# Adding beta to the kept rows inside the aggregation loop of a GNN and mixture-of-experts kernel, and loading the last stage's first rows in 14 pieces

## The chip, the cores and the metric

The kernel runs on one core of a Trainium2 chip. The metric is the device time of one execution in microseconds (us); lower is better. The time before is the median of three runs.

## What is computed

There are 6250 nodes with 256 features each and 200,000 edges. Two blocks follow each other, each with a residual connection:

```python
x = x + gnn(layernorm(x))            # gnn: (sum over edges + itself) @ W1 + b1, @ W2 + b2
# the experts, on layernorm(x):
gate_logits = x @ gate_w + gate_b
topk_vals, topk_idx = jax.lax.top_k(gate_logits, 2)      # 16 experts
moe = softmax-weighted sum of the two experts' outputs   # relu(x @ w1 + b1) @ w2 + b2
y = x + moe
out = (y - mu) / jnp.sqrt(var + 1e-5) * gamma + beta
x = x_before_this_block + out
```

The last line is what this change is about. The result is `x + (normalised y) * gamma + beta`, so the sum `x + beta` can be made long before `y` exists. The kernel makes it, puts it aside in DRAM (`xb_d`), and reads it back in the last stage.

## The kernel before, in words

The nodes are cut into NT = 49 tiles of 128 rows. The work is written out by hand for each engine, and the engines wait for each other by semaphores only. Each engine, and each engine's DMA queue, goes through its program in order, so what stands behind a wait also waits. Almost all of SBUF is one array, `arena`, which several stages use one after the other. The stages are:

1. The edges are sorted on VectorE, and `y = layernorm(x) @ W1 @ W2` is made and stored to `y_d`.
2. Aggregation. One pass over 49 tiles; a loop `Fori(0, X)` with three tiles in its body (TU = 3), and one last tile. For each tile VectorE makes one-hot matrices (`onehots`, L743). TensorE multiplies them into a count matrix (`build`, L1266), ScalarE copies it to fp16 (L1106), and TensorE multiplies it with the rows of `y` (`dense`, L1276). GpSimd fetches the tile's sorted keys with an indirect DMA (L365) and adds the tile's own row of `y` to `x_sb` (four instructions, L370 to L377, on the rows `nat` that SyncE loads in `own_tile`, L465). VectorE then adds TensorE's result to `x_sb` in two steps (`add_rows`, L755 and L757) and takes statistics (L760). After L757 the tile of `x_sb` has its final value; this is counted by `s_x1`. GpSimd may run ahead of this: it is held back only by `s_wT`, the transposition of earlier keys on TensorE (L1259). Between its row loads SyncE also loads the experts' weights (L473) from which ScalarE takes norms.
3. Gate and routing. ScalarE makes `yn`, the normalised rows (L1132, counted by `s_yn`). TensorE and VectorE compute the gate's logits for all tiles. VectorE then picks two experts for each row (`top_k` as a chain of full-size instructions, L819 to L825, twice), ranks the rows by expert and makes the lists `token` and `target`. At the same time GpSimd waits for the last `yn` and then adds `beta` to all 49 tiles of `x_sb` in a loop (L386, `s_xb`). SyncE stores `yn` whole (L502) and then `x_sb` whole (L504, `s_parked`).
4. Weights. Each expert's weights are loaded and split into two fp16 halves by ScalarE (L1151) and VectorE (L926). The halves lie over `x_sb` and `yn`. ScalarE therefore waits for `s_parked` first.
5. Experts. The sorted rows are cut in NCH = 113 chunks. For each chunk `j` TensorE transposes the gathered rows (`chunk_T`, L1364), and does `up` (L1377) and `down` (L1389). SyncE copies the first weights of the chunk's expert into one of four buffers (L535, 512 KB), four chunks ahead, and loads the two biases (L540, L543). At chunk 12 (`j == 3 * UR`) SyncE also calls `reload(0)` (L521), which loads the first seven tiles of `yn_d` and of `xb_d` for the last stage, 896 KB each. GpSimd gathers rows (L393) and scatters results (L406).
6. Last stage. In seven groups of seven tiles (GR = 7) the experts' results are loaded and mixed with `yn`, normalised, multiplied with `gamma`, and the row of `x + beta` is added. SyncE loads `yn_d` and `xb_d` of a group with `reload(g)`.

Of the kernel before, what the change touches and what calls it, by code (L numbers as in the profile page):

```python
# [5 lines left out]
def prog(nc, x, src, dst, W1, b1, W2, b2, gate_w, gate_b, ew1, eb1, ew2, eb2, gamma, beta, out, keys_d, y_d, o_d, xb_d, yn_d):  # L6
# [6 lines left out]
    DS = bass.ds  # L13
# [4 lines left out]
    NP = 128  # L18
# [36 lines left out]
    with ctx:  # L55
# [151 lines left out]
        def take(*shape, dt=fp32):  # L207
# [24 lines left out]
        bet = carve(F, NP)  # L232
# [50 lines left out]
        s_eb = sem("s_eb")  # L283
        s_sum, s_bound, s_root, s_scales = (sem(n) for n in ("s_sum", "s_bound", "s_root", "s_scales"))
        s_stg = [sem(f"s_stg{u}") for u in range(8)]
        s_whi, s_wlo, s_parked = sem("s_whi"), sem("s_wlo"), sem("s_parked")
# [5 lines left out]
        s_sqr, s_y, s_v3, s_std3, s_sh3, s_norm, s_fin, s_xb = (  # L292
            sem(n) for n in ("s_sqr", "s_y", "s_v3", "s_std3", "s_sh3", "s_norm", "s_fin", "s_xb"))
# [24 lines left out]
        def _(pool):  # L318
# [107 lines left out]
        def _(sp):  # L426
# [17 lines left out]
            sp.dma_start(eb1q[:, :], eb1.rearrange("e (c n) -> (e c) n", c=128 // X)).then_inc(s_eb1, 16)  # L444
            sp.wait_ge(s_z, 2)
# [20 lines left out]

            def tiles_of(r):
                with sp.Fori(0, X) as e:
                    for u in range(TU):
                        own_tile(r, e * TU + u, u)  # L470
                    for a, w in enumerate((ew1, ew2)):
                        sp.wait_ge(s_sq, (r * X + e) * 2 + a + 1)
                        sp.dma_start(wld[a], w[DS(e, 1), :, :].rearrange("e (p c) n -> p (e c n)", p=128)  # L473
                                     ).then_inc(s_wld[a], 16)
                sp.wait_ge(s_self, r * NT + NT)
                sp.dma_start(nat[:, 0, :], y_d[(NT - 1) * NP:NT * NP, :]).then_inc(s_nat[0], 16)

# [21 lines left out]
            sp.dma_start(bet[:, :], beta.rearrange("(a n) -> a n", a=1).to_broadcast([NP, F])).then_inc(s_gam, 16)  # L499
            sp.dma_start(b1r, eb1.rearrange("e (a n) -> (e a) n", a=HA)).then_inc(s_b1r, 16)  # L500
            sp.wait_ge(s_yn, NT)
# [27 lines left out]
            sp.wait_ge(s_parked, 16)  # L529
            for j in range(NCH):  # L530
                this = expert(words, j, nc.sync)
                if j >= UR:
                    if j >= 2 * UR:
                        sp.wait_ge(s_l1, 2 * HA + (j - UR + 1) * HA)
                    sp.dma_start(ups[j % UR], wts[:, DS(this, 1), 0:2 * UPS].rearrange("p e n -> p (e n)")).then_inc(s_ups[j % UR], 16)  # L535
                if j == 3 * UR:
                    reload(0)
                if j >= WB:
                    sp.wait_ge(s_hh, 2 * (j - WB + 1))
                sp.dma_start(b1s[:, j % WB, :], b1T[:, DS(this * HA, HA)]).then_inc(s_bias[j % WB], 16)  # L540
                if j >= WB:
                    sp.wait_ge(s_eo, j - WB + 1 + LR)
                sp.dma_start(wb2[j % WB], eb2[DS(this, 1), :].to_broadcast([128, F])).then_inc(s_bias[j % WB], 16)  # L543
# [20 lines left out]
        def _(dve):  # L564
# [273 lines left out]
            dve.wait_ge(s_rank, 1)  # L838
            link(V.tensor_copy(total.rearrange("p e k -> p (e k)").rearrange("p (b n) -> p b n", b=4), ps[0:NP, 4:8, 0:KT * X // 4]))
# [111 lines left out]
            def result(j, u, turn):  # L951
                dve.wait_ge(s_ffn, j + 1 + 2)
                dve.wait_ge(s_bias[j % WB], j // WB * 32 + 32)
                if not (isinstance(turn, int) and turn == 0):
                    dve.wait_ge(s_store[u], turn * 16)
                V.scalar_tensor_tensor(eo[:, u, :], ps[:, 4 + u % 2, F:2 * F], back[:, 1:2], wb2[j % WB],
                                       ALU.mult, ALU.add).then_inc(s_eb, 1)
                dve.wait_ge(s_eb, j + 1)
                V.scalar_tensor_tensor(eo[:, u, :], ps[:, 4 + u % 2, 0:F], back[:, 1:2], eo[:, u, :],  # L959
                                       ALU.mult, ALU.add).then_inc(s_eo, 1)  # L960
# [13 lines left out]
            def mix(g):  # L974

                cols = slice(g * GR, (g + 1) * GR)
                dve.wait_ge(s_back[g % 4], g // 4 * 32 + 32)
# [21 lines left out]
            def finish(g, a, b, n):  # L999
                dve.wait_ge(s_norm, g * GR + b)  # L1000
                these = own[g][0][:, a:b, :]
                V.tensor_tensor(these, these, gam[:, :].rearrange("p (t f) -> p t f", t=1).to_broadcast([NP, b - a, F]),
                                ALU.mult).then_inc(s_sh3, 1)
                dve.wait_ge(s_sh3, n + 1)
                V.tensor_tensor(these, these, own[g][1][:, a:b, :], ALU.add).then_inc(s_fin, 1)

            for g in range(NT // GR):
                mix(g)
                if g:
                    finish(g - 1, 0, GR, g - 1)  # L1010
                root(g)
            finish(NT // GR - 1, 0, 4, NT // GR - 1)
            finish(NT // GR - 1, 4, GR, NT // GR)
# [4 lines left out]
        def _(act):  # L1018
# [126 lines left out]
            act.wait_ge(s_parked, 16)  # L1145
# [285 lines left out]
```

## Time and profile before

| | before |
|---|---|
| median of 3 runs | 1543.11 us (1541.82 to 1544.47) |
| the profiled execution's own time | 1547.51 us |
| its span, first to last instruction | 1545.8 us |
| granted TensorE clock, mean | 0.891 of full speed |
| busy: TensorE matmul, VectorE, ScalarE, GpSimd | 76%, 78%, 64%, 39% of the span |
| HBM | 101 GB/s over the span |

The share of an engine is a mean over stages which have different limits, so it doesn't say what a change in one stage is worth. The span runs from the first to the last instruction. The execution's own time is 1.71 us longer. The rows below tell which stage waits for what. Times in them are in us from the start of the span unless marked ns.

### The profile page before, as it was taken

Reading aid. Unit: us, or ns where it says so; the run is one execution under the profiler, and the core shown is the slowest. Engines: PE = TensorE matmul, PEld = TensorE weight load, DVE = VectorE, ACT = ScalarE, POOL = GpSimd, SP = SyncE. Lnnn points to the kernel's source line nnn. Section 1 sums busy time; section 2 is a strip of 40 time slices with the busy share of each in tenths; the row PEclk is TensorE's granted clock in tenths of the full one; section 3 lists DMA queues with packets and bytes.
Section 4 is the critical chain, followed back from the end, with each engine's and each line's share of the span. In section 5 each row is a group of like instructions: output and inputs, shape, how many; then the busy total and the mean of one; then the engine's idle time right before and its main releaser. Section 6 shows DMA issues by size and latency. Waiting matters only on the chain.

```text
span 1545.8 us, 31973 instructions
## 1 busy us (share of the span) xinstructions
PE 1172.7 (76%) x9909; PEld 778.4 (50%) x9909; DVE 1204.4 (78%) x2024; ACT 995.4 (64%) x2086; POOL 600.4 (39%) x561
## 2 busy tenths in 40 slices
PE   3048309999999999999999999303289999999300
PEld 2035205555555555555555557302278888888200
DVE  7999978777777767777776655889778888888497
ACT  5747866666666666666666667007668888888365
POOL 2000018444334433444443201701067777777310
PEclk9579759999999999999999999757599999999755
DMA  8012351110111111011111100637799999999797
GB/s 239 0 35 82 111 172 40 40 42 28 41 40 41 42 40 41 18 42 40 41 29 40 33 0 26 210 107 250 245 330 313 324 324 319 318 321 322 233 365 257
DMA packets 144024, 214.10 MB, mean 139 GB/s; under 512 B 29812, under 2 KB 110219, under 8 KB 143828
## 3 DMA queue, kind: packets, MB, share of 16 engines
q1 hardware_dynamic: 126666, 166.02, 32.4%
q0 software_dynamic: 15936, 45.91, 9.5%
q10 hardware_dynamic: 1330, 1.05, 0.4%
q8 instruction: 45, 0.74, 0.2%
q14 instruction: 47, 0.39, 0.1%
HBM read 114.07 MB, written 41.46 MB: 101 GB/s over the span
## 4 chain that ended last, share of the span: by engine, by line
PE 58%; DVE 23%; ACT 7%; DMA 6%; SPq 3%; issue 2%; POOL 0%; ACTq 0%; DVEq 0%; POOLq 0%
PE ps L1276 36%; PE ps L1266 9%; PE ps L1377 5%; PE ps L1389 5%; ACT arena L1162 4%; DVE keys L667 4%; DVE keys L666 4%; DMA arena<-xb_d 2%; ACT arena L1166 1%; DVE keys L820 1%; DVE arena L949 1%; PE ps L1313 1%; DVE arena L693 1%; DVE stats L642 1%; ACT arena L1151 1%
## 5 line engine op out<-in xcount | busy, mean ns | idle before, releaser
L1276 PE MATMUL ps<-arena 128*128 128x512 f16 x2548 | 654.4, 379 | 0.0
L1106 ACT ACTIVATE arena<-ps 128x512 f16<-128x512 f32 x637 | 379.8, 597 | 233.6 <-PE ps L1266 230.8
L743 DVE TENSOR_TENSOR arena<-kp,arena 128x1664 f16<-128x1664 f16 x196 | 225.2, 1149 | 121.0 <-PE ps L1266 65.4
L1276 PEld LDWEIGHTS ps<-arena 128*128 128x128 f16 x2548 | 222.7, 98 | 151.4 <-issue 0.8
L1266 PEld LDWEIGHTS ps<-arena 128*128 128x128 f16 x2548 | 195.8, 98 | 146.1 <-DVE arena L743 4.1
L1266 PE MATMUL ps<-arena 128*128 128x128 f16 x2548 | 246.5, 219 | 3.9 <-DVE arena L743 3.9
L743 DVE TENSOR_TENSOR arena<-listed,arena 128x1664 f16<-128x1664 f16 x196 | 231.5, 1181 | 0.0
L1162 ACT ACTIVATE arena<-ps,b1s,back 128x128 f32<-128x128 f32 x452 | 180.5, 449 | 64.6 <-DVE arena L949 43.0
L393 POOL DMA_INDIRECT xr<-yn_d,token x113 | 131.7, 1166 | 138.9 <-DVE target L920 71.5
L1377 PE MATMUL ps<-arena,keys 128*128 128x128 f16 x2616 | 165.1, 220 | 4.7 <-DMA keys<-arena 4.6
L1389 PE MATMUL ps<-arena 128*128 x904 | 165.7, 326 | 0.7 <-DVE arena L949 0.4
L1377 PEld LDWEIGHTS ps<-arena,keys 128*128 128x128 f16 x2616 | 155.5, 98 | 5.9 <-issue 4.8
L949 DVE TENSOR_TENSOR arena<-arena 128x256 f16<-128x256 f32 x226 | 95.2, 421 | 56.5 <-ACT arena L1166 55.6
L406 POOL DMA_INDIRECT o_d<-arena,target x113 | 112.0, 991 | 67.6 <-DVE arena L959 64.0
L365 POOL DMA_INDIRECT arena<-keys_d,idx x49 | 53.4, 1090 | 193.0 <-PE ps L1259 183.9
L370 POOL TENSOR_TENSOR small<-arena 128x256 f32<-128x256 f16 x49 | 54.8, 1118 | 149.4 <-DMA arena<-y_d 148.5
L1389 PEld LDWEIGHTS ps<-arena 128*128 128x128 f16 x904 | 83.6, 98 | 45.7 <-issue 2.1
L1166 ACT ACTIVATE arena<-arena 128x256 f16<-128x256 f32 x226 | 94.2, 417 | 7.2
L375 POOL TENSOR_SCALAR small<-small,scale 128x256 f32<-128x256 f32 x49 | 88.7, 1810 | 10.1 <-POOL small L372 10.1
L1030 ACT ACTIVATE arena<-arena,thr 104x1924 f16<-104x1924 int32 x49 | 92.3, 1885 | 0.0
L353 POOL DMA_DIRECT2D keys_d<-keys x1 | 0.7, 727 | 209.2 <-DVE bit L579 209.2
L755 DVE SCALAR_TENSOR_TENSOR arena<-ps,scale,arena 128x256 f32 (+1 forms) x49 | 23.7, 483 | 72.5 <-PE ps L1276 72.5
(267 smaller groups left out, 1590.6 us busy)
## 6 DMA issues: line engine op xcount, KB each, us to landing
keys<-arena SPq DMA_DIRECT2D x109, 512.0 KB
keys<-in_L_ffn_w_dram SPq DMA_DIRECT2D x44, 512.0 KB, 3.7
arena<-in_L_ffn_b_dram SPq DMA_DIRECT2D x113, 128.0 KB
arena<-y_d SPq DMA_DIRECT2D x101, 128.0 KB, 2.4
arena<-in_L_ffn_w_dram SPq DMA_DIRECT2D x16, 512.0 KB, 10.1
y_d<-arena SPq DMA_DIRECT2D x49, 128.0 KB, 1.8
yn_d<-arena SPq DMA_DIRECT2D x1, 6272.0 KB, 20.2
xb_d<-arena SPq DMA_DIRECT2D x1, 6272.0 KB, 19.9
```

What stands on the lines that cost most here:

```text
L393: nc.gpsimd.indirect_dma_start(out=xr[:, j % XR, :], out_offset=None, in_=yn_d, in_offset=bass.IndirectOffsetOnAxis(ap=token[:, j:j + 1], ...
L406: nc.gpsimd.indirect_dma_start(out=o_d, out_offset=bass.IndirectOffsetOnAxis(ap=target[:, j:j + 1], axis=0), in_=eo[:, j % LR, :], in_offs ...
L743: last = V.tensor_tensor(hot[:, part, :].rearrange("p g (v w) -> p g v w", w=4), values.rearrange("p (g v w) -> p g v w", g=1, w=4).to_bro ...
L949: V.tensor_tensor(hT[:, u, 1, part], hs[:, u, part], hT[:, u, 0, part], ALU.subtract).then_inc(s_hl, 1)
L1030: A.activation(junk[:, S % 2, :], srcs, ACT.Sign, bias=thr[0:R, S:S + 1], scale=2.0, accum_out=sums[:, S:S + 1]).then_inc(s_sign, 1)
L1106: A.activation(aT[:, g, :], ps[:, (u * NG + g) % 3, :], ACT.Copy).then_inc(s_at, 1)
L1162: A.activation(hs[:, j % 2, a * 128:(a + 1) * 128], ps[:, 2 + 4 * (j % 2) + m, (a % 2) * 128:(a % 2 + 1) * 128], ACT.Relu, bias=b1s[:, j % ...
L1166: A.activation(hT[:, j % 2, 0, part], hs[:, j % 2, part], ACT.Copy).then_inc(s_hh, 1)
L1266: last = T.matmul(ps[:, (u * NG + g) % 3, j * 128:(j + 1) * 128], ohk[:, g * 4 + j, :], ohs[:, g * 4 + j, :], start=True, stop=True)
L1276: last = T.matmul(ps[:, 3 + u, :], aT[:, g, j * 128:(j + 1) * 128], yk[:, g * 4 + j, :], start=g == j == 0, stop=g == NG - 1 and j == 3)
L1377: last = T.matmul(ps[:, 2 + 4 * u + m // 2, (m % 2) * 128:(m % 2 + 1) * 128], held_[:, w * UPS + a * EH + m * 128:w * UPS + a * EH + (m + ...
L1389: last = T.matmul(ps[:, 4 + u, F:2 * F] if h else ps[:, 4 + u, :], hT[:, u, h, m * 128:(m + 1) * 128], both[:, 0:F] if h else both, start= ...
```

## The change

- GpSimd no longer adds `beta` after the aggregation. Inside the aggregation loop, at the end of its work for tile S, it waits until tile S-2 is final (`s_x1`) and writes `x + beta` for it into one of the first three slots of `xr`, a tile buffer that is unused at this time. It first waits until the slot's earlier content has been stored.
- SyncE stores each such tile from its queue, three tiles late (`park`), between its loads of own rows and weights. The one large store of `x_sb` is gone. So is ScalarE's wait for it, which now is a wait for `s_xb`.
- `beta` is loaded at the start of the kernel into a free part of `listed`. VectorE waits for `s_xb` before it writes over that part.
- The seven tiles of `yn_d` and the seven of `xb_d` for the first group of the last stage are loaded in 14 transfers of one tile (128 KB) each, one for each chunk from 12 to 25, in place of two transfers of 896 KB at chunk 12.
- Two semaphores are replaced by VectorE's general one (`link`). This keeps the same instructions and the same waits.

```diff
@@ gpsimd, before and inside the aggregation loop
+            pool.wait_ge(s_gam, 16)
+            for u in range(TU):
+                pool.sem_inc(s_parked[u], 16)
+
+            def with_beta(r, S):
+                pool.wait_ge(s_x1, r * NT + S + 1 + TU)
+                pool.wait_ge(s_parked[S % TU], (r * turns(S % TU) + S // TU) * 16 + 16)
+                apart(pool)
+                P.tensor_tensor(xr[:, S % TU, :], x_sb[:, S, :], bet, ALU.add).then_inc(s_xb, 1)
+
             with pool.Fori(0, rounds) as r:
...
                     P.tensor_tensor(x_sb[:, S, :], x_sb[:, S, :], tmp[0], ALU.add).then_inc(s_self, 1)
+                    if S >= 2:
+                        with_beta(r, S - 2)
+                with_beta(r, NT - 2)
+                with_beta(r, NT - 1)
...
-            pool.wait_ge(s_gam, 32)
-            pool.wait_ge(s_yn, NT)
-            with pool.Fori(0, NT) as t:
-                nc.gpsimd.tensor_tensor(x_sb[:, DS(t, 1), :].rearrange("p a f -> p (a f)"),
-                                        x_sb[:, DS(t, 1), :].rearrange("p a f -> p (a f)"), bet[:, :], ALU.add
-                                        ).then_inc(s_xb, 1)
@@ sync
+            def park(r, S, u):
+                sp.wait_ge(s_xb, r * NT + S + 1)
+                sp.dma_start(xb_d[DS(S * NP, NP), :], xr[:, u, :]).then_inc(s_parked[u], 16)
+
+            def three_tiles(r, e, parks):
+                for u in range(TU):
+                    own_tile(r, e * TU + u, u)
+                    if parks:
+                        park(r, (e - 1) * TU + u, u)
+                for a, w in enumerate((ew1, ew2)):
+                    sp.wait_ge(s_sq, (r * X + e) * 2 + a + 1)
+                    sp.dma_start(wld[a], w[DS(e, 1), :, :].rearrange("e (p c) n -> p (e c n)", p=128)
+                                 ).then_inc(s_wld[a], 16)
+
             def tiles_of(r):
...
+                three_tiles(r, 0, False)
+                with sp.Fori(1, X) as e:
+                    three_tiles(r, e, True)
...
-            sp.wait_ge(s_xb, NT)
-            sp.dma_start(xb_d.rearrange("(t p) f -> p t f", p=NP), x_sb).then_inc(s_parked, 16)
...
-                if j == 3 * UR:
-                    reload(0)
+                if 0 <= j - 3 * UR < 2 * GR:
+                    k, t = divmod(j - 3 * UR, GR)
+                    sp.dma_start(own[0][k][:, t, :], (yn_d, xb_d)[k][t * NP:(t + 1) * NP, :]).then_inc(s_back[0], 16)
@@ vector, ahead of L839
+            dve.wait_ge(s_xb, rounds * NT)
@@ scalar, ahead of L1146
-            act.wait_ge(s_parked, 16)
+            act.wait_ge(s_xb, rounds * NT)
```

## Rows read from the trace of the kernel before

**Rows 1.** Busy time by engine in one stretch of the aggregation (busy us, count).

```profile
core 0: us, PE busy (x) PEld busy (x) DVE busy (x) ACT busy (x) POOL busy (x), PEclk, DMA share, GB/s
240.00:925.00 685.00, 685.00 (x5058) 391.41 (x5057) 492.50 (x529) 443.57 (x879) 284.85 (x235) 1.00 0.12 35
```

**Rows 2.** The chain that ended last, from 925 to 1160 us (start, us, what).

```profile
981.62 16.88 DVE keys L820
...
1144.52 10.09 DMA keys<-arena
```

**Rows 3.** VectorE's instructions in order of time, around the first choice of experts.

```profile
980.62 0.97 DVE L819 TENSOR_REDUCE small<-arena 128x49 f32<-128x784 f32 x1
981.62 16.86 DVE L820 TENSOR_TENSOR keys<-arena,small 128x784 f32<-128x784 f32 x1
...
1006.09 1.60 DVE L820 TENSOR_TENSOR keys<-arena,small 128x784 f32<-128x784 f32 x1
```

**Rows 4.** GpSimd's instructions in order of time, from 925 us on.

```profile
932.59 2.19 POOL L381 IOTA arena<- 1x1808 f32 x1 [55.41 <-DVE arena L757]
963.55 33.47 POOL L386 TENSOR_TENSOR arena<-arena 128x256 f32 x49 [28.78 <-ACT arena L1132]
```

**Rows 5.** VectorE at the end of the aggregation, in order of time.

```profile
934.09 0.73 DVE L784 TENSOR_SCALAR kp<-kp,state 128x128 uint16<-128x128 uint16 x1
```

**Rows 6.** Groups of GpSimd instructions in the aggregation (busy us, mean ns, idle before).

```profile
L377 POOL TENSOR_TENSOR arena<-arena,small 128x256 f32<-128x256 f32 x49 | 42.7, 872 | 4.1
```

**Rows 7.** VectorE over one tile of the aggregation, in order of time.

```profile
505.48 0.48 DVE L755 SCALAR_TENSOR_TENSOR arena<-ps,scale,arena 128x256 f32 x1 [1.29 <-PE ps L1276]
506.00 0.48 DVE L757 SCALAR_TENSOR_TENSOR arena<-ps,scale,arena 128x256 f32 x1
...
508.18 1.02 DVE L743 TENSOR_TENSOR arena<-kp,arena 128x1664 f16<-128x1664 f16 x1 [1.03 <-ACT arena L1099]
...
519.70 0.48 DVE L755 SCALAR_TENSOR_TENSOR arena<-ps,scale,arena 128x256 f32 x1 [1.29 <-PE ps L1276]
```

**Rows 8.** GpSimd at the same tile, in order of time.

```profile
507.28 1.03 POOL L365 DMA_INDIRECT arena<-keys_d,idx  x1 [6.43 <-PE ps L1259]
```

**Rows 9.** DMA issues in the aggregation (count, KB each, median us to landing).

```profile
arena<-y_d SPq DMA_DIRECT2D x49, 128.0 KB, 3.1
arena<-keys_d,idx POOLq DMA_INDIRECT x49, 2.7
```

**Rows 10.** TensorE in the expert stage around chunk 12, in order of time.

```profile
1132.41 0.38 PE L1364 MATMUL ps<-ident,xr 128*128 128x128 f32 x2
...
1138.13 0.38 PE L1364 MATMUL ps<-ident,xr 128*128 128x128 f32 x2
...
1154.74 2.72 PE L1377 MATMUL ps<-arena,keys 128*128 128x128 f16 x24 [4.59 <-DMA keys<-arena]
...
1158.70 0.38 PE L1364 MATMUL ps<-ident,xr 128*128 128x128 f32 x2
```

**Rows 11.** SyncE's DMA queue at the same place, in order of time.

```profile
1138.51 0.59 SPq L521 DMA_DIRECT2D listed<-yn_d  x1
1139.14 1.51 SPq L521 DMA_DIRECT2D listed<-xb_d  x1
1140.79 2.72 SPq L540 DMA_DIRECT2D b1s<-arena  x1
...
1144.52 0.59 SPq L535 DMA_DIRECT2D keys<-arena  x1
...
1146.80 1.18 SPq L535 DMA_DIRECT2D keys<-arena  x1
```

**Rows 12.** Busy time by engine in two stretches of the expert stage.

```profile
1141.00:1155.00 14.00, 9.37 (x108) 7.49 (x107) 7.95 (x20) 7.34 (x20) 7.94 (x8) 0.97 1.04 377
1160.00:1270.00 110.00, 110.00 (x1308) 91.53 (x1306) 91.66 (x231) 90.18 (x232) 83.31 (x77) 1.00 0.95 320
```

**Rows 13.** The two large loads of chunk 12 (KB each, median us to landing).

```profile
listed<-yn_d SPq DMA_DIRECT2D x1, 896.0 KB, 9.7
listed<-xb_d SPq DMA_DIRECT2D x1, 896.0 KB, 13.4
```

More of the change, by code:

```diff
@@ L231, in prog @@
         gam = carve(F, NP)
-        bet = carve(F, NP)
+        bet = listed[0:NP, 3456:3456 + F]
         GB = (0, 1, 4, 5, 6)
@@ L281, in prog @@
             sem(n) for n in ("s_ct", "s_xh", "s_xl", "s_l1", "s_hs", "s_hh", "s_hl", "s_ffn", "s_eo"))
-        s_eb = sem("s_eb")
         s_sum, s_bound, s_root, s_scales = (sem(n) for n in ("s_sum", "s_bound", "s_root", "s_scales"))
         s_stg = [sem(f"s_stg{u}") for u in range(8)]
-        s_whi, s_wlo, s_parked = sem("s_whi"), sem("s_wlo"), sem("s_parked")
+        s_whi, s_wlo = sem("s_whi"), sem("s_wlo")
+        s_parked = [sem(f"s_parked{u}") for u in range(TU)]
         s_back = [sem(f"s_back{u}") for u in range(4)]
@@ L291, in prog @@
         s_ob = [[sem(f"s_ob{h}{k}") for k in range(2)] for h in range(2)]
-        s_sqr, s_y, s_v3, s_std3, s_sh3, s_norm, s_fin, s_xb = (
-            sem(n) for n in ("s_sqr", "s_y", "s_v3", "s_std3", "s_sh3", "s_norm", "s_fin", "s_xb"))
+        s_sqr, s_y, s_v3, s_std3, s_norm, s_fin, s_xb = (
+            sem(n) for n in ("s_sqr", "s_y", "s_v3", "s_std3", "s_norm", "s_fin", "s_xb"))
         block = ctx.enter_context(nc.Block())
@@ L444, in _ @@
             sp.dma_start(eb1q[:, :], eb1.rearrange("e (c n) -> (e c) n", c=128 // X)).then_inc(s_eb1, 16)
+            sp.dma_start(bet, beta.rearrange("(a n) -> a n", a=1).to_broadcast([NP, F])).then_inc(s_gam, 16)
             sp.wait_ge(s_z, 2)
@@ L465, in own_tile @@
                 sp.dma_start(nat[:, u, :], y_d[DS(S * NP, NP), :]).then_inc(s_nat[u], 16)
-            def tiles_of(r):
[L468 to L474, printed above, removed]
+            def park(r, S, u):
[10 more added lines that the diff above has]
+                                 ).then_inc(s_wld[a], 16)
+            def tiles_of(r):
+                three_tiles(r, 0, False)
+                with sp.Fori(1, X) as e:
+                    three_tiles(r, e, True)
                 sp.wait_ge(s_self, r * NT + NT)
                 sp.dma_start(nat[:, 0, :], y_d[(NT - 1) * NP:NT * NP, :]).then_inc(s_nat[0], 16)
+                for u in range(TU):
+                    park(r, NT - 1 - TU + u, u)
+                park(r, NT - 1, 0)
             sp.wait_ge(s_first, 1)
@@ L498, in _ @@
             sp.dma_start(gam[:, :], gamma.rearrange("(a n) -> a n", a=1).to_broadcast([NP, F])).then_inc(s_gam, 16)
-            sp.dma_start(bet[:, :], beta.rearrange("(a n) -> a n", a=1).to_broadcast([NP, F])).then_inc(s_gam, 16)
             sp.dma_start(b1r, eb1.rearrange("e (a n) -> (e a) n", a=HA)).then_inc(s_b1r, 16)
+            for u in range(TU):
+                sp.wait_ge(s_parked[u], rounds * (16 * turns(u)) + 16)
             sp.wait_ge(s_yn, NT)
             sp.dma_start(yn_d.rearrange("(t p) f -> p t f", p=NP), yn).then_inc(s_ynd, 16)
-            sp.wait_ge(s_xb, NT)
-            sp.dma_start(xb_d.rearrange("(t p) f -> p t f", p=NP), x_sb).then_inc(s_parked, 16)
             sp.wait_ge(s_erow, 1)
@@ L528, in _ @@
             sp.wait_ge(s_wlo, X)
-            sp.wait_ge(s_parked, 16)
             for j in range(NCH):
@@ L838, in _ @@
             dve.wait_ge(s_rank, 1)
+            dve.wait_ge(s_xb, rounds * NT)
+            apart(dve)
             link(V.tensor_copy(total.rearrange("p e k -> p (e k)").rearrange("p (b n) -> p b n", b=4), ps[0:NP, 4:8, 0:KT * X // 4]))
@@ L955, in result @@
                     dve.wait_ge(s_store[u], turn * 16)
-                V.scalar_tensor_tensor(eo[:, u, :], ps[:, 4 + u % 2, F:2 * F], back[:, 1:2], wb2[j % WB],
-                                       ALU.mult, ALU.add).then_inc(s_eb, 1)
-                dve.wait_ge(s_eb, j + 1)
+                link(V.scalar_tensor_tensor(eo[:, u, :], ps[:, 4 + u % 2, F:2 * F], back[:, 1:2], wb2[j % WB],
+                                            ALU.mult, ALU.add))
                 V.scalar_tensor_tensor(eo[:, u, :], ps[:, 4 + u % 2, 0:F], back[:, 1:2], eo[:, u, :],
@@ L976, in mix @@
                 cols = slice(g * GR, (g + 1) * GR)
-                dve.wait_ge(s_back[g % 4], g // 4 * 32 + 32)
+                dve.wait_ge(s_back[g % 4], g // 4 * 32 + 32 + (2 * GR - 2) * 16 * (g % 4 == 0))
                 landed = g // 2 * 16 + (32 if g == NT // GR - 1 else 16)
@@ L997, in root, with finish @@
                 V.tensor_tensor(mean[:, cols], shift[:, cols], rstd[:, cols], ALU.mult).then_inc(s_v3, 1)
-            def finish(g, a, b, n):
+            def finish(g, a, b):
                 dve.wait_ge(s_norm, g * GR + b)
                 these = own[g][0][:, a:b, :]
-                V.tensor_tensor(these, these, gam[:, :].rearrange("p (t f) -> p t f", t=1).to_broadcast([NP, b - a, F]),
-                                ALU.mult).then_inc(s_sh3, 1)
-                dve.wait_ge(s_sh3, n + 1)
+                link(V.tensor_tensor(these, these, gam[:, :].rearrange("p (t f) -> p t f", t=1).to_broadcast([NP, b - a, F]), ALU.mult))
                 V.tensor_tensor(these, these, own[g][1][:, a:b, :], ALU.add).then_inc(s_fin, 1)
@@ L1009, in _ @@
                 if g:
-                    finish(g - 1, 0, GR, g - 1)
+                    finish(g - 1, 0, GR)
                 root(g)
-            finish(NT // GR - 1, 0, 4, NT // GR - 1)
-            finish(NT // GR - 1, 4, GR, NT // GR)
+            finish(NT // GR - 1, 0, 4)
+            finish(NT // GR - 1, 4, GR)
         @block.scalar
```

## The prediction, made before the change was run

> **What bounds the kernel now.** I read the chain that ended last first, then the order of time on each engine wherever that chain showed a long single piece, then the busy time by stage, and the DMA queue last.
>
> In the aggregation TensorE is busy for 685.00 of 685.00 us, while VectorE is busy for 492.50 and GpSimd for 284.85 [rows 1]. A tile takes 519.70 - 505.48 = 14.22 us [rows 7]. So per tile VectorE has 14.22 x (1 - 492.50/685) = 4.0 us to spare and GpSimd 8.3 us. What the change adds here costs nothing unless it makes TensorE wait.
>
> Between the aggregation and the weights the chain is VectorE's alone. One piece of it stands out: the first L820 takes 16.88 us [rows 2]. The same instruction on the same shape takes 1.60 us the second time [rows 3]. GpSimd's loop of 49 additions runs without a gap from 963.55 to 963.55 + 33.47 = 997.02 us [rows 4], and the long L820 ends at 981.62 + 16.86 = 998.48, which is 1.46 us after it. So I read the 16.86 us as waiting for GpSimd's loop, followed by 1.6 us of work. L819 before it, with one SBUF input, takes 0.97 us in the middle of the same loop; L820 reads two. The Trainium skill ("SBUF — State Buffer", Who interferes with whom) has it that a VectorE instruction with two SBUF inputs and a GpSimd instruction that reads SBUF exclude each other for a whole instruction. By that rule, too, the wait would be gone with the loop.
>
> In the expert stage TensorE is again busy throughout, 110.00 of 110.00 us [rows 12], with 2.86 us for each chunk ((1138.13 - 1132.41)/2, rows 10). Its one large hole follows the two loads of chunk 12. The weights copy issued at 1144.52 takes 10.09 us to land and is on the chain [rows 2]. TensorE idles 4.59 us for it and then does its 24 matmuls in 2.72 us [rows 10]. From 1138.13 to 1158.70 there are five chunks, 20.57 us for 14.30: 6.27 us lost in all [rows 10].
>
> **The change part by part.**
>
> *The loop L386 is taken away.* The first L820 falls from 16.86 to 1.60 us: **-15.26 us** [rows 3]. Every step behind it on VectorE is linked to it, and SyncE's weight loads, TensorE's table and ScalarE's split follow from VectorE's results, so I move all of them by the whole amount. What could become late next is the store of yn, but it was issued when the last yn was made and is not moved by L820; the store of x_sb, which came behind it and lay under VectorE's chain, falls out.
>
> *49 additions inside the aggregation.* The nearest rows are L377, the same shape in this stage, with 872 ns, and the loop itself with 33.47/49 = 683 ns [rows 4, 6]: 33 to 43 us of GpSimd, or 0.9 of the 8.3 us per tile. VectorE can lose as much once per tile to a collision. The addition for a tile starts when L757 ends (506.48), and ends near 507.4, while VectorE does its statistics and then sits idle until 508.18 [rows 7]. And VectorE has 4.0 us to spare. Cost: 0 (bounds 0 and, with no cover at all, 43).
>
> *The new wait on GpSimd.* Behind the addition for tile S-2 stands the key fetch for tile S+1. It used to be fetched three tiles ahead, and is now fetched about 2.1 us after the end of tile S-2. It takes 1.03 + 2.7 us [rows 8, 9] and TensorE wants it 1.8 us into tile S: GpSimd's old release by TensorE's key transposition came at 507.28, that is 1.8 us after VectorE takes up the finished tile at 505.48. So 14.2 + 1.8 - 2.1 - 3.7 = 10.2 us remain. Cost: 0. GpSimd's four instructions for tile S+1 then end some 8 us after tile S-2, far ahead of VectorE's use of them.
>
> *The stores and waits on SyncE.* Between SyncE's row loads now stand 49 stores of 128 KB and 49 waits for the addition. A row load for tile S comes behind the store of tile S-4 at the latest, so it is issued about 2 us after tile S-4 ends and lands 3.1 us later [rows 9]. GpSimd wants it a tile later: 9 us to spare. The weights for the norms are loaded up to 7 us later than now, and ScalarE wants them in the middle of the next but one tile, over 14 us later. The DMA engines are 12% busy here [rows 1]. Cost: 0.
>
> *The end of the aggregation.* Here nothing covers. GpSimd does the last addition between L757 and the iota L381. L784, a step of VectorE's chain, ends at 934.82, just when the iota ends (932.59 + 2.19 = 934.78), though it handles only 128 two-byte elements per partition [rows 4, 5]. I read this as the same exclusion. The iota now starts one addition later, so L784 ends later by 0.7 to 0.9: **+0.75 us** (bounds 0 and 0.9).
>
> *14 transfers in place of two.* Steady traffic is 320 GB/s; one more tile per chunk adds 131,072 bytes in 2.86 us, 46 GB/s, and makes 366 GB/s for 14 chunks. Right after the two large loads the queues carried 377 GB/s for 14 us [rows 12]. So the demand fits with 3% to spare, if the mix moves as well in small pieces. The other end: no room above 320 GB/s, and each tile costs 131,072/320,000 = 0.41 us, 5.7 us in all. The second limit is SyncE itself. With nothing to wait for, one chunk's issues took 1146.80 - 1144.52 = 2.28 us; one more issue is 0.59 us and a gap of 0.16 [rows 11], 3.03 us against 2.86, so SyncE may lag 14 x 0.17 = 2.4 us in the end, of a lead of four chunks. Before, the harm came from 4.9 us of traffic (1.835 MB at 377 GB/s) in front of one copy, with issues that lasted 1.51 and 2.72 us [rows 11] and landings of 9.7 and 13.4 us [rows 13]. I keep 1.0 us of the 6.27 (bounds 0 and 5.7), near the lower end because 377 is a measured rate with the same kinds of transfers in the queue: **-5.3 us**.
>
> A rule of the Trainium skill speaks against this part: "DMA: Bandwidth & Descriptors" (Measured) advises batches of at least 1 MiB, and gives 64 KB transfers 138 GB/s against 341 at 1 MB. By that rule, as an estimate, 1.835 MB would take up to 13.3 us in place of 5.4 at the larger size, and the stretch would gain nothing. The rows show that 128 KB bias loads in every chunk live with a total of 320 GB/s, since many transfers are under way at once.
>
> *The rest* (link for two semaphores, beta loaded early, VectorE's and ScalarE's waits for the additions, which end near 934 us): the same waits or waits long met. Cost: 0. The last stage is untouched.
>
> **The sum.** -15.26 + 0.75 - 5.3 = -19.8 us. Against the profiled execution: 1547.51 - 19.8 = 1527.7. That execution lay 4.40 us above the median of the runs; I carry the difference over to the median: 1543.11 - 19.8 = **1523.3 us**, 1.3% faster.
>
> **The rivals.**
>
> *A. The pieces don't help.* One more issue and one more tile per chunk keep SyncE or the queues behind for 14 chunks, TensorE waits in small parts, 5.7 us in all or as much as before. For it: the queues are already 95% busy at 320 GB/s [rows 12]. Against it: 377 GB/s. The time is 1543.11 - 15.26 + 0.75 - 0 to 0.6 = 1528.3 on average. The skill's rule on batches leads to this case. Chance 0.16.
>
> *B. L820 was not waiting for the loop*, but for instance for the large store of yn beside it. Then the 15.26 us stay: 1543.11 + 0.75 - 5.3 = 1538.6. Against it: its end fits the loop's end within 0.14 us of its own duration. Chance 0.04.
>
> *C. Slower: GpSimd's wait reaches TensorE.* The key fetch stands behind an addition that waits for VectorE, which waits for TensorE. If the fetch came more than 10.2 us later than I reckon, each tile would be longer by the rest. The gain of 19.8 us is used up at 19.8/49 = 0.40 us per tile. At 1 us per tile it would be 1543.11 - 19.8 + 49 = 1572. Against it: the 10.2 us. Chance 0.05.
>
> *D. In part*: aggregation longer by 0.05 to 0.3 us a tile through VectorE's collisions, 1526 to 1538. Chance 0.07.
>
> **How the numbers follow.** My forecast has 0.68. Its own range is 1519.5 (no stall left, 1522.3 less what runs scatter) to 1526. Taking in A and the near part of D gives 1519 to 1531, and leaves out B, C and the rest of D, about 0.13. A measurement of this kernel tells about 0.2% (3 us) from no change. Faster by more: 0.68 + 0.16 + 0.04 + 0.06 = 0.94. Within: 0.01. Slower: 0.05.
>
> **What the profile after would show.** The first L820 at 1.6 us like the second. No work of GpSimd between the iota and the first gather, and the whole chain up to the weights about 14.5 us earlier. L784 ending with the later iota, near +0.75 us. TensorE busy without a hole in the aggregation and the tile still 14.22 us; the aggregation's last matmul at the same time as before within 1 us. In the expert stage chunks of 2.86 us from chunk 12 to 25, with a hole of a microsecond at most, and no issue of SyncE above 2 us. It would be wrong if TensorE waits for keys (L1259) or for one-hots (L1266) in the aggregation, if L820 stays long, or if L1377 waits for its weights copies in several chunks.

## The result, and the profile after

| | before | after |
|---|---|---|
| median of 5 runs, first measurement | 1544.47 us (1541.82 to 1549.64) | 1536.52 us (1532.96 to 1538.03) |
| ratio, 95% interval | | 0.9934 [0.9917, 0.9951] |
| profiled execution: own time, span | 1547.51, 1545.8 us | 1536.88, 1534.6 us |
| granted TensorE clock, mean | 0.891 | 0.890 |

The kernel is faster, but by 0.66% and not by the 1.3% that I forecast; 1536.5 lies outside my range. In the later measurements one execution of the kernel before (2082.74 us) and one of the kernel with a piece every sixth chunk (2048.99 us) ran at a granted clock of 0.62 and 0.63 in place of 0.89, and the ratios leave them out. One row for each step of the prediction follows, from the trace after; line numbers are those of the kernel after.

VectorE at the choice of experts, in order of time, answers to [rows 3]. L840 is the comparison that was L820:

```profile
986.52 0.97 DVE L839 TENSOR_REDUCE small<-arena 128x49 f32<-128x784 f32 x1
987.53 1.60 DVE L840 TENSOR_TENSOR keys<-arena,small 128x784 f32<-128x784 f32 x1
...
996.73 1.59 DVE L840 TENSOR_TENSOR keys<-arena,small 128x784 f32<-128x784 f32 x1
```

Both comparisons now take 1.6 us, where the first took 16.86. The 15.26 us are gone in full. But L839 begins at 986.52 and not at 980.62 [rows 3], 5.90 us later than before, so something ahead of it lost time.

GpSimd, then VectorE, at the end of the aggregation, in order of time [rows 4, 5]; L366 is the last addition of beta, L804 was L784:

```profile
937.82 0.72 POOL L366 TENSOR_TENSOR xr<-arena,listed 128x256 f32<-128x256 f32 x1 [12.83 <-DVE arena L777]
938.50 2.19 POOL L395 IOTA arena<- 1x1808 f32 x1
```

```profile
939.42 1.32 DVE L804 TENSOR_SCALAR kp<-kp,state 128x128 uint16<-128x128 uint16 x1
```

The iota ends at 940.69 and L804 at 940.74. L804 took 0.73 us and takes 1.32: 0.59 of the 5.90 us.

Busy time in the same stretch of the aggregation [rows 1], and one tile on VectorE [rows 7]:

```profile
core 0: us, PE busy (x) PEld busy (x) DVE busy (x) ACT busy (x) POOL busy (x), PEclk, DMA share, GB/s
240.00:925.00 685.00, 685.00 (x5053) 391.36 (x5052) 534.37 (x532) 443.14 (x881) 368.12 (x285) 1.00 0.14 44
```

```profile
510.68 0.48 DVE L775 SCALAR_TENSOR_TENSOR arena<-ps,scale,arena 128x256 f32 x1 [1.29 <-PE ps L1295]
...
524.90 0.48 DVE L775 SCALAR_TENSOR_TENSOR arena<-ps,scale,arena 128x256 f32 x1 [1.29 <-PE ps L1295]
```

TensorE is still busy without a hole and a tile still takes 14.22 us. VectorE is busy 42 us more and GpSimd 83 us more, 0.9 and 1.7 us per tile. The additions themselves (L366) are only 34.8 of the 83 us, 0.73 us each. The rest is that older instructions of GpSimd take longer now: L385, which was L375, takes 2.32 us on average where it took 1.82. VectorE's one-hots (L763, was L743) went from 1.16 to 1.26 us. None of it shows in the time.

Where, then, are the other 5.3 us? The sort ended later. The first step behind it, where `idx` is made, began at 219.12 us before (L719) and at 223.47 after (L739). ScalarE's waits in the stage ahead of it, for the stores of tiles of y, show three long ones, of 3.13, 3.14 and 2.92 us. The first:

```profile
111.50 0.38 ACT L1091 ACTIVATE arena<-ps 128x256 f16<-128x256 f32 x1 [3.13 <-DMA y_d<-arena]
```

The usual length of this wait is 0.9 us. VectorE, which takes the low halves between steps of the sort, waited behind ScalarE right after each of the three (1.4, 1.4 and 0.8 us), and 0.6 us once more at L739. In the trace before it has none of these waits. They make 4.2 of the 4.35 us. From the sort on, before took 1545.8 - 219.12 = 1326.7 us and after 1534.6 - 223.47 = 1311.1: **15.6 us less**. Of the last missing microsecond 0.7 us are the first tiles: 13.49 us between the first two before, 14.21 after. The granted clock is 1.00 in both traces there, and why the first trace of before is shorter isn't known.

TensorE in the expert stage, in order of time. L1383 is `chunk_T`, L1396 `up` [rows 10]:

```profile
1157.56 0.38 PE L1383 MATMUL ps<-ident,xr 128*128 128x128 f32 x2
...
1160.42 0.38 PE L1383 MATMUL ps<-ident,xr 128*128 128x128 f32 x2
1161.55 1.50 PE L1396 MATMUL ps<-arena,keys 128*128 128x128 f16 x24 [0.75 <-DMA keys<-arena]
...
1164.19 0.38 PE L1383 MATMUL ps<-ident,xr 128*128 128x128 f32 x2
1165.46 1.50 PE L1396 MATMUL ps<-arena,keys 128*128 128x128 f16 x24 [0.89 <-DMA keys<-arena]
...
1168.10 0.38 PE L1383 MATMUL ps<-ident,xr 128*128 128x128 f32 x2
```

The first of these chunks takes 2.86 us, the next two 3.77 and 3.91. The one hole of 6.1 us has become seven of 0.35 to 1.05 us between the 21st and the 29th chunk, 4.6 us together. From the first L1383 to the last `down` (L1408) the stage takes 332.93 us, before 334.71: 1.8 us gained where I had 5.3. SyncE's queue shows why [rows 11]:

```profile
1139.05 0.49 SPq L554 DMA_DIRECT2D keys<-arena  x1
1139.59 0.58 SPq L557 DMA_DIRECT2D listed<-yn_d  x1
1140.32 0.73 SPq L560 DMA_DIRECT2D b1s<-arena  x1
1141.24 0.49 SPq L563 DMA_DIRECT2D arena<-in_L_ffn_b_dram  x1
1142.10 0.49 SPq L554 DMA_DIRECT2D keys<-arena  x1
```

There is no pause in it but the 0.7 to 0.8 us per chunk between the issues, and this round of 3.05 us is the shortest of the 14. From the first chunk with a piece to the last SyncE's round is 48.4/14 = 3.46 us, while TensorE's is 2.86. My forecast of 3.03 us had the piece at 0.59 us, the next issue (L560) at 0.54 and the last (L563) at 0.44. On average over the 14 rounds they take 0.72, 0.82 and 0.63 us.

### The profile page after: what moved, and what is told of

Read it like the earlier page. It is cut to its first block, busy times and chain, and to the rows that moved or that the text cites. A ratio compares the mean times of both kernels' runs of the same rounds, so it can differ in the third digit from the quotient of the medians.

```text
span 1534.6 us, 32069 instructions
## 1 busy us (share of the span) xinstructions
PE 1175.1 (77%) x9909; PEld 779.7 (51%) x9909; DVE 1227.8 (80%) x2024; ACT 995.4 (65%) x2086; POOL 646.0 (42%) x561
## 3 DMA queue, kind: packets, MB, share of 16 engines
q10 hardware_dynamic: 1330, 1.05, 0.4%
## 4 chain that ended last, share of the span: by engine, by line
PE 67%; DVE 20%; DMA 7%; SPq 2%; ACT 2%; issue 1%; ACTq 0%; POOL 0%; DVEq 0%; POOLq 0%
PE ps L1295 36%; PE ps L1285 9%; PE ps L1396 9%; PE ps L1408 8%; DVE keys L687 4%; DVE keys L686 4%; DMA arena<-xb_d 2%; PE ps L1383 1%; PE ps L1332 1%; DVE stats L662 1%; ACT arena L1170 1%; DMA y_d<-arena 1%; DVE arena L713 1%; DVE keys L703 1%; DVE keys L704 1%
## 5 line engine op out<-in xcount | busy, mean ns | idle before, releaser
L763 DVE TENSOR_TENSOR arena<-kp,arena 128x1664 f16<-128x1664 f16 x196 | 249.4, 1272 | 83.6 <-ACT arena L1118 56.5
L763 DVE TENSOR_TENSOR arena<-listed,arena 128x1664 f16<-128x1664 f16 x196 | 246.3, 1257 | 0.0
L1396 PE MATMUL ps<-arena,keys 128*128 128x128 f16 x2616 | 163.9, 219 | 3.6 <-DMA keys<-arena 2.6
L1408 PE MATMUL ps<-arena 128*128 x904 | 165.5, 326 | 0.6 <-DVE arena L971 0.4
L366 POOL TENSOR_TENSOR xr<-arena,listed 128x256 f32<-128x256 f32 x49 | 35.6, 726 | 302.5 <-DVE arena L777 302.5
L1396 PEld LDWEIGHTS ps<-arena,keys 128*128 128x128 f16 x2616 | 153.8, 98 | 6.7 <-DVE arena L964 4.1
L385 POOL TENSOR_SCALAR small<-small,scale 128x256 f32<-128x256 f32 x49 | 112.4, 2295 | 10.1 <-POOL small L382 10.1
L1408 PEld LDWEIGHTS ps<-arena 128*128 128x128 f16 x904 | 83.5, 98 | 45.3 <-issue 1.6
L1383 PE MATMUL ps<-ident,xr 128*128 128x128 f32 x226 | 43.7, 277 | 43.0 <-DVE arena L948 43.0
```

Source lines behind the costliest of these rows:

```text
L763: last = V.tensor_tensor(hot[:, part, :].rearrange("p g (v w) -> p g v w", w=4), values.rearrange("p (g v w) -> p g v w", g=1, w=4).to_bro ...
L1396: last = T.matmul(ps[:, 2 + 4 * u + m // 2, (m % 2) * 128:(m % 2 + 1) * 128], held_[:, w * UPS + a * EH + m * 128:w * UPS + a * EH + (m + ...
L1408: last = T.matmul(ps[:, 4 + u, F:2 * F] if h else ps[:, 4 + u, :], hT[:, u, h, m * 128:(m + 1) * 128], both[:, 0:F] if h else both, start= ...
```

## The experiments

For these, three figures of each trace are compared: when the step behind the sort starts ("sort"), how long the expert stage takes from the first transposition to the start of the last `down` ("experts"), and the mean round of SyncE from chunk 12 to 25 ("round"). The last two don't hang on the sort. Where only one time is given, the kernel was executed once.

**The changed kernel again.**

> The changed kernel once more, for the 4.3 us by which its sort (the step where idx is made, L719 before, L739 after) ended later than before's in the first pair of profiles. If this delay is scatter of one execution, the step comes near 219 us in this profile and the kernel is about 12 to 16 us faster than before. If the change causes it (the early load of beta, or another layout of the programs), the step comes near 223 us again and the kernel is 8 to 11 us faster.

Measured: 1531.52 us against 1546.98, ratio 0.9899 [0.9883, 0.9915]. Sort 223.53, experts 332.64, round 3.46. The sort was late again, yet the kernel is 15.5 us faster, so this one trace doesn't separate the two readings; the next three do. The traced execution, the one with the late sort, took 1536.27 us, and the other three 1530.43 to 1531.61.

**The additions alone, and the pieces alone.** The first has the two large loads of `reload(0)` again, the second is the kernel before with the pieces. The edit of the first (shortened; VectorE's wait for these loads counts to the new number):

```diff
-                if 0 <= j - 3 * UR < 2 * GR:
-                    k, t = divmod(j - 3 * UR, GR)
-                    sp.dma_start(own[0][k][:, t, :], (yn_d, xb_d)[k][...]).then_inc(s_back[0], 16)
+                if j == 3 * UR:
+                    reload(0)
```

> The additions in the aggregation kept, the rows for the last stage loaded in two transfers again. If the 14 pieces saved 1.7 us as the first two profiles say (4.6 us of holes in place of 6.3), this is about 1.7 us slower than the changed kernel, with a hole of about 6 us near chunk 13. My prediction had 5.3 us.

> The kernel before with the 14 pieces alone. If their worth is what the profiles say, 1 to 2 us faster than before, that is within the scatter; the first L820 still takes about 16.9 us; the chunks from about the 22nd on stretch by 4 to 5 us in all. By my prediction it would be 5.3 us faster. The sort ends near 219 us if beta's early load caused the delay, since it isn't in this kernel.

Measured: the additions alone 1531.60 us, 0.9908 [0.9891, 0.9925]; the pieces alone 1547.01, 1.0002 [0.9990, 1.0014]. The additions are the whole gain, 15.4 us, and the pieces are worth nothing, within about 2 us. Experts 331.74 and 333.89. In the first the hole after chunk 13 was 4.0 us. In the second the comparison L820 took 16.82 us, and the sort came at 224.55, though this kernel doesn't load beta early. So the late sort isn't the change's. The first of these two had it at 219.25. The first two tiles of the aggregation were 14.2 us apart in both, so that part isn't the additions' either; the 13.49 us of the first trace of before were not seen again.

**The kernel before again.**

> The kernel before once more. If the end of the sort scatters from one execution to the next whatever the kernel, L719 lies at 219 or at 223 to 225 us here. The hole after the two large loads is 4 to 6 us: with the same two loads it was 6.07 in before and 4.01 in the kernel with the additions alone.

Measured: one time of 1544.40 us, sort 218.40, experts 331.33. The holes at this place came to 3.6 us. So the 6.3 us of my rows were the upper end of what two large loads cost. A part of them was TensorE's clock. In the first trace of before, behind the idle 4.59 us, the granted clock was 0.50 (the lower level, 1.2 GHz); the same 24 matmuls as elsewhere took 2.72 us in place of 1.50, and `down` 1.61 in place of 1.46. In the second trace it stayed at 1.00 behind 2.69 us. Busy time by engine in one microsecond of the first trace (granted clock 0.50, third number from the end), then the matmuls of the second:

```profile
1155.00:1156.00 1.00, 1.00 (x13) 1.00 (x11) 0.57 (x2) 0.40 (x1) 0.00 (x0) 0.50 1.01 371
```

```profile
1154.03 1.50 PE L1377 MATMUL ps<-arena,keys 128*128 128x128 f16 x24 [2.69 <-DMA keys<-arena]
```

In the kernel with the additions alone the hole of 4.0 us was 2.40 us idle, and the rest was again matmuls of 2.72 us at 0.50. Three traces with the two loads have 334.71, 331.74 and 331.33 us for the experts (mean 332.6). Seven with the 14 pieces have 332.6 to 334.0 (mean 333.3).

**Half the rows, and one row.** `[0:64, t, :]`, then `[0:1, t, :]` in place of `[:, t, :]` in each piece, from as many rows of DRAM.

> The changed kernel, but each of the 14 pieces loads only 64 of its 128 rows (the other rows of the first group's yn and x + beta are left out): the same number of issues, half the bytes and half the descriptors. From the first L1383 to the last L1408 the changed kernel takes 332.9 us, of which 4.6 us are holes between chunk 20 and 28. If SyncE's extra issue per chunk (about 0.6 us against 0.3 to spare) is what falls behind, the holes stay near 4 us. If it is the bytes (366 GB/s wanted), the demand falls to 343 GB/s and the holes to below 1.5 us.

> The same with one row in each piece (127 of 128 rows left out): 14 issues and hardly a byte. If SyncE's issue is what falls behind, 3 to 5 us of holes stay between chunk 18 and 30. If bytes or descriptors are, no hole is left and the stage takes about 328.5 us.

Measured: half the rows: one time of 1531.36 us, experts 331.99, 4.1 us of holes from chunk 17 to 30, round 3.45 us. Half the bytes, the same round. One row: 1527.56 us, experts 327.72, no hole, round 3.04. My two readings both fail in part. Bytes aren't it, and neither is the bare issue. The issue behind the piece tells more, in SyncE's queue with half the rows, then with one row:

```profile
1138.21 0.59 SPq L557 DMA_DIRECT2D listed<-yn_d  x1
1138.95 0.95 SPq L560 DMA_DIRECT2D b1s<-arena  x1
```

```profile
1131.19 0.44 SPq L557 DMA_DIRECT2D listed<-yn_d  x1
1131.78 0.49 SPq L560 DMA_DIRECT2D b1s<-arena  x1
```

The next issue (L560) takes 1.01 us on average behind 64 rows and 0.82 behind 128, against 0.49 without a piece. The piece itself takes 0.60 us with 64 rows, 0.72 with 128 and 0.44 with one. So a piece costs its own 0.6 to 0.7 us, a gap, and 0.3 to 0.5 us of the next.

**All bytes, one issue less.** The counterpart: for chunks 12 to 25 the first bias isn't loaded.

```diff
-                sp.dma_start(b1s[:, j % WB, :], b1T[:, DS(this * HA, HA)]).then_inc(s_bias[j % WB], 16)
+                if 0 <= j - 3 * UR < 2 * GR:
+                    sp.sem_inc(s_bias[j % WB], 16)
+                else:
+                    sp.dma_start(b1s[:, j % WB, :], b1T[:, DS(this * HA, HA)]).then_inc(s_bias[j % WB], 16)
```

> The changed kernel without the loads of the first bias (L560, 2 KB) for the chunks 12 to 25, that is while the pieces are issued; their biases are those of an earlier chunk. The pieces and all their bytes stay. SyncE's period per chunk was 3.46 us with pieces of 128 rows and 3.45 with 64, against 2.86 of TensorE. If SyncE's queue is the limit, its period falls by about 0.6 us to 2.8 to 2.95 and the holes between chunk 18 and 30 vanish (below 1 us, stage about 328 to 329 us). If the bytes are the limit, the period stays above 3.3 and the holes stay at 4 us.

Measured: one time of 1530.72 us, round 2.94 us, no hole, experts 327.66 us, which is what the kernel with one row takes. The stretches of the expert stage with the pieces in it, in this kernel (TensorE busy first, GB/s last):

```profile
1130.00:1140.00 10.00, 9.97 (x115) 7.99 (x113) 8.65 (x22) 8.15 (x22) 6.95 (x7) 1.00 1.01 370
1140.00:1150.00 10.00, 10.00 (x128) 8.45 (x126) 8.17 (x22) 7.97 (x21) 7.73 (x8) 1.00 1.00 353
1150.00:1160.00 10.00, 10.00 (x115) 8.21 (x114) 8.57 (x22) 8.36 (x23) 7.68 (x8) 1.00 1.01 369
```

The queues carry 353 to 370 GB/s, close to the 366 that I worked out, and TensorE has no hole. In the changed kernel they carry 310 to 331 at this place:

```profile
1130.00:1140.00 10.00, 9.96 (x117) 7.91 (x115) 8.64 (x22) 8.20 (x22) 6.73 (x8) 1.00 0.95 331
1140.00:1150.00 10.00, 10.00 (x123) 8.48 (x122) 8.17 (x22) 8.16 (x22) 7.73 (x8) 1.00 0.91 310
1150.00:1160.00 10.00, 10.00 (x121) 8.20 (x119) 8.57 (x22) 7.25 (x19) 7.67 (x8) 1.00 0.97 326
```

With one issue of 2 KB less per chunk the queues carry 40 GB/s more. So the limit was not what they can move, but what SyncE's queue hands them.

**Fewer or wider apart.** One piece every sixth chunk; 8 loads of two tiles every second chunk; the same every tenth chunk, with GpSimd's iota held until the first yn is made (`pool.wait_ge(s_yn, 1)`). The edit of the last, shortened:

```diff
-                if 0 <= j - 3 * UR < 2 * GR:
+                if j >= 3 * UR and (j - 3 * UR) % 10 == 0 and (j - 3 * UR) // 10 < 8:
...
+                    sp.dma_start(own[0][k][:, 2 * t:2 * t + n, :], ...)      # n = 2, the last one 1
```

> The changed kernel with one piece every sixth chunk, 12 to 90. If the stretch came from the rate at which pieces were added (SyncE needs 3.46 us per chunk with a piece against 2.86 of TensorE, and the lead of four chunks is used up after nine), the lag of 0.6 us per piece is made good before the next and no chunk is stretched: 4 to 5 us faster than the changed kernel. If each piece costs its time wherever it stands, it is the same as the changed kernel.

> The changed kernel with 8 transfers of two tiles (256 KB; the last of each array one tile) every second chunk from 12 to 26 in place of 14 of one tile: the same bytes per chunk, half the issues. If SyncE's issues fall behind, the lag per chunk halves and the holes between chunk 18 and 30 fall from 4.6 us to below 1.5. If bytes do, they stay at 3 to 5 us.

> The changed kernel with 8 transfers of two tiles every tenth chunk from 12 to 82 and GpSimd's iota held until the first yn is made. SyncE has 0.3 to 0.6 us more to do in 8 of 113 chunks, far apart: if its queue is what counts, no lag builds up, the stage takes about 329 us against 332.8 of the changed kernel, L804 ends 1 us earlier, and the kernel is 4 us faster than the changed one, 19 to 20 us faster than before. If each byte costs its time at 320 GB/s, the stage stays at 332 to 333 us.

Measured: every sixth: four times of 1528.77 to 1536.16 us, 0.9891 [0.9874, 0.9908], so not the 4 to 5 us faster than the changed kernel that I expected. Experts 331.68; some holes of up to 0.7 us stand behind pieces far from each other, so the lag that builds up isn't the whole cost of a piece. Pairs: round 3.20, 1.2 us of holes up to chunk 30 as expected, experts 330.42, one time of 1531.15. Bytes and rows are those of the 14 pieces, the issues are 8: this, too, speaks for the issues. Pairs every tenth: 1529.39 against 1546.67, 0.9892 [0.9874, 0.9909], experts 330.01, not my 329. It is 17.3 us below before by the medians, not my 19 to 20, and 2 more than the changed kernel in its second measurement; the intervals overlap.

**What held L820 off.** GpSimd's loop is put back at its old place, once as `x_sb + x_sb` and once as memset (x_sb is changed where nothing reads it any more), then the memset loop three times over. ScalarE waits for the loop before it writes over `x_sb`.

```diff
+            pool.wait_ge(s_yn, NT)
+            for t in range(NT):
+                P.tensor_tensor(x_sb[:, t, :], x_sb[:, t, :], x_sb[:, t, :], ALU.add).then_inc(s_old, 1)
+            pool.wait_ge(s_old, NT)
```

> The changed kernel with GpSimd's loop of 49 tensor_tensor instructions put back at its old place, after the last yn, as x_sb + x_sb into x_sb, which nothing reads any more. By my theory the first comparison of the choice of experts (L820 before) again lasts until this loop ends, 16 to 17 us, and the kernel loses the 15.3 us again. If the old wait came from something else that the change removed (the store of x_sb, the wait for s_parked), it stays at 1.6 us.

> The same loop with memset, which only writes (x_sb is set to zero, which nothing reads any more). If the two engines exclude each other on reads (what I think of an instruction with two SBUF inputs), the comparison takes 1.6 us though GpSimd is busy. If any SBUF work of GpSimd holds it off, it lasts until the loop ends.

> The loop of memsets three times over, so that it lasts from about 966 to 1004 us and covers the first comparison (L840), which was not so in the shorter one. If only GpSimd's reads of SBUF exclude an instruction with two SBUF inputs, L840 takes 1.6 us in the midst of it. If its writes do too, it waits for the end of the pass in which it stands, up to 12 us.

Measured, GpSimd and VectorE in the kernel with the reading loop (one time of 1546.55 us):

```profile
968.11 27.96 POOL L402 TENSOR_TENSOR arena<-arena 128x256 f32<-128x256 f32 x49 [28.50 <-ACT arena L1159]
```

```profile
986.46 11.07 DVE L848 TENSOR_TENSOR keys<-arena,small 128x784 f32<-128x784 f32 x1
```

The loop was shorter than I expected and ended at 996.07. The comparison ended at 997.53, 1.46 us later, the same 1.46 us as before the change [rows 3, 4]. The short memset loop took only 12.47 us and had ended before the comparison began, so it told nothing. The long one covers it:

```profile
965.34 38.43 POOL L403 MEMSET arena<- 128x256 f32 x147 [28.47 <-ACT arena L1160]
```

```profile
983.71 1.61 DVE L849 TENSOR_TENSOR keys<-arena,small 128x784 f32<-128x784 f32 x1
```

Amid memsets the comparison takes 1.61 us. A GpSimd loop that reads SBUF holds it off, one that only writes doesn't. The Trainium skill has both halves of this in "SBUF — State Buffer", Who interferes with whom, and the traces agree (11.07 and 1.61 us). They show one thing more: the comparison got no turn between two instructions of the reading loop, about 0.6 us each, but waited for the loop's last.

**Six slots for y, and everything together.** ScalarE's waits for the stores of y were the visible part of the late sort. The ring of tiles on their way to `y_d` gets six slots in place of three (`yb[:, t % 6]`, a semaphore for each). The last kernel also has one piece every sixth chunk and the held iota.

> The changed kernel with six slots instead of three for the tiles of y on their way to y_d (ScalarE then waits for the store of six tiles ago, L1091), which takes three semaphores from elsewhere. In four of six profiles the sort ended at 223.5 to 224.7 us, in two at 219.2; in the late ones ScalarE waited up to 3.3 us for a store and VectorE for ScalarE. If those waits are the whole of it, the sort ends at 219 us or earlier in every execution, the median falls by 2 to 4 us against the changed kernel and the scatter narrows. If the lateness has another source, nothing changes.

> All that helped or should: the additions in the aggregation, one piece every sixth chunk, six slots, and GpSimd's iota L395 held until the first yn is made, so that VectorE's L804 is not held off by it. Against before: -15.3 (loop) -0.6 (L804 back to below 0.73, as nothing of GpSimd runs beside it) -3 (holes) -2 to -4 (slots): 20 to 22 us faster. If the iota wasn't what L804 ended with, L804 stays at 1.3 us.

Measured: six slots 1532.37 us, 0.9907 [0.9887, 0.9928]; together 1529.16 against 1545.76, 0.9890 [0.9867, 0.9912], experts 330.13. Sort 218.48 in both, and ScalarE has no wait for a store left. But the six-slot kernel isn't measurably faster than the changed one in its second measurement, where I expected 2 to 4 us, and the last kernel is 16.6 us faster than before, not 20 to 22. VectorE's step at the end of the aggregation, in the last kernel:

```profile
935.10 0.26 DVE L805 TENSOR_SCALAR kp<-kp,state 128x128 uint16<-128x128 uint16 x1
```

It was 0.73 us before and 1.32 after: with the iota out of its way it takes 0.26.

## Why the prediction failed, step by step

**The loop.** Forecast -15.26 us, measured -15.26, with the cause shown by the reading loop. Right.

**The aggregation.** Forecast 0 for 49 additions, waits and stores. Right: 14.22 us per tile with 42 us more work on VectorE. Between the first and the last tile there are 681.88 us after, and 681.88 in the kernel before, run again, which has no additions there (681.17 in its first trace).

**The end of the aggregation.** Forecast +0.75, measured +0.59. Right in that the step ends with the iota (0.26 us without it). But I called it the same exclusion as the loop's, and it is another one: this step has one input in SBUF, and the iota reads none.

**The 14 pieces.** This step failed. I forecast that 1.0 of 6.27 us of holes would be left. In the first pair of traces 4.6 were left and the stage gained 1.8; over all traces nothing was gained. Two limits were in the step. The bytes I had right: the queues moved 353 to 370 GB/s. What I had wrong is the cost of a piece in SyncE's queue. I forecast a round of 3.03 us, 2.28 and a piece of 0.75; it was 3.46. The piece's issue took 0.72 us on average and not the 0.59 of the one interval that I went by, and the two issues behind it grow. The 2.28 us, though from a single interval, don't look wrong, as the round without pieces has some slack. It takes 2.86 us only because the queue keeps step with TensorE. Its last issue is long then and short when SyncE is late, here in the trace before:

```profile
1133.56 1.14 SPq L543 DMA_DIRECT2D arena<-in_L_ffn_b_dram  x1
...
1145.99 0.44 SPq L543 DMA_DIRECT2D arena<-in_L_ffn_b_dram  x1
```

Behind the pairs, rounds without a load took as little as 2.44 us. So with 3.46 us the lag was 14 x 0.60 = 8.4 us and not 2.4. TensorE waited for 4.6 of it, and by subtraction the lead of four chunks took 3.8.

Rival A had this outcome, and SyncE as one of its two causes, with a chance of 0.16. Its gain of 14.8 us is near the 15.5 of the second measurement. The 6.27 us, too, were one execution's, with the clock at half for a part of it; another had 3.6. The case that I had worked out by the Trainium skill's advice on batches ("DMA: Bandwidth & Descriptors", Measured), no gain in this stretch, came out. But the advice is on the size of a transfer, and with the same 128 KB pieces among them the queues carried 353 to 370 GB/s once SyncE had room. So the outcome came from another cause.

**The sum.** Of the forecast 19.8 us the profiled executions show 1547.51 - 1536.88 = 10.6. Of the missing 9.2 the pieces are 3.5, the late sort 4.35, the first tiles 0.7, and the rest lies in small parts. I had the chain up to the weights 14.5 us earlier; the first transposition of the experts came at 1099.86 us in place of 1109.31, 9.45 us earlier. The medians show 8.0. Here my carrying over added to the miss: I took the profiled execution as 4.4 us above a median of three runs, and the median of before has since been 1544.5, 1547.0, 1545.8 and 1546.7 in four sets. The base of 1543.1 was low.

**What stays open.** The sort ended at 218.4 to 219.4 us in nine traces with three slots and at 222.5 to 224.7 in six, with and without the change. Six slots took the waits for stores away, in two traces. Why some stores take 2 us longer isn't known, and the times of the six-slot kernel scatter as much (1530.16 to 1534.17). The two measurements of the changed kernel, 0.9934 and 0.9899, have intervals that don't meet. The late sort may be the difference. In three kernels of the second set the traced execution had it, and took 1536.27 us (the changed kernel), 1536.16 (every sixth) and 1551.62 (pieces alone), where the median of their other executions was 1531.4, 1529.2 (without the one of 2048.99) and 1546.4. In the first set the one traced execution had it (1536.88 us), and three of the other four took 1535.06 to 1538.03. So most of that set may have had the late sort. That the first pair of traces has 15.6 us from the sort on also speaks for the second measurement. It is not shown, as those other executions have no trace.

## What to carry to other kernels

If an instruction of an otherwise known length ends just after another engine's loop, suspect that it waited for that loop. The difference to its twin is then what the loop costs, and here it came back in full. Before adding an issue to a DMA queue, add up its round (issues and the gaps between them) against the period of the engine it feeds. Take the round from a place where the queue is late, since elsewhere it only shows the engine's period, and leave room for the issues behind the new one to grow, however few the bytes. Take the cost of a stall and the base time from more than one execution: here one hole was 6.3 us in one and 3.6 in the next, and the sort moved by 5 us.

## What the hardware showed that I hadn't expected

An issue of 64 rows delays SyncE's next issue no less than one of 128 does (1.01 and 0.82 us on average in place of 0.49), and one of a single row hardly does. The DMA queues moved 370 GB/s where a share of 0.95 busy at 320 seemed to say that they were nearly full. A VectorE comparison with two fp32 inputs in SBUF got no turn in a GpSimd loop that reads SBUF until the loop ended (16.86 us in place of 1.60), while memsets didn't hold it off (1.61). And a GpSimd iota, which reads no SBUF, does hold off a VectorE instruction on two-byte data with one SBUF input (0.26 us without it, up to 1.32 beside it). Last, the clock: behind 2.40 us without work TensorE's granted clock was 0.50 in one execution, and behind 2.69 us it stayed at 1.00 in another.
